# Filler matmuls, a condition held as one row, and a reordered attention schedule in an adaLN transformer block on eight cores

## Chip, cores and metric

The kernel runs on all 8 NeuronCores of one Trainium2 chip, one batch element per core, with no communication between them. The metric is the device time in microseconds (us) of the slowest core, the median of several runs.

## What is computed

```python
mod = silu(c) @ w_ada + b_ada            # c: 256 -> six vectors of 256
h = layernorm(x) * (1 + scale_msa) + shift_msa        # x: 256 tokens x 256
q, k, v = split(h @ w_qkv + b_qkv)                    # 16 heads of 16
h = (softmax(q k^T / 4) v) @ w_proj + b_proj
x = x + h * gate_msa
h = layernorm(x) * (1 + scale_mlp) + shift_mlp
x = x + (gelu(h @ w1 + b1) @ w2 + b2) * gate_mlp      # 256 -> 1024 -> 256
```

Everything is float32, per batch element.

## The kernel before

The order on each engine is written out by hand, and engines meet only at semaphores. An instruction that waits holds back all that stands behind it on its engine.

**Start.** PE runs ten bf16 filler matmuls (line 239, `keep_warm`) while the inputs come. SP issues the loads of `x`, then `wqk`, `wv`, the bias rows, `wgate` 1, `wp`, `wada2`; ACT's queue has `col` (bias columns and the condition copied to all 128 partitions) and the 512 KB of `wada1`. DVE makes the statistics of each half of `x` (L625 to L629), POOL the power -0.5 (L730), DVE the normalised `xn` (L618). The first modulation is four DVE multiply-reduces of 128x256 (L599), one for each half of scale 1 and shift 1, against `silu_row` in all partitions. PE transposes `xn` (L243); ACT and DVE turn the two PSUM banks into `h1` (L539, L645). Then come 16 matmul passes for q and k (L253).

**Attention.** q and k are split in a high and a low float32r piece. For heads 0 to 7, selection matmuls (L267, L271, `stacks`) stack the pieces, and ACT (L511, L515) and DVE (L585) copy them to `q_pad` and `k_stack`; for heads 8 to 15, SP and POOL copy them by DMA (L208, L211, L706, L753). For each pair of heads PE makes the scores once (L311, `scores_max`), DVE takes their maximum over keys (L592), and two small DMAs for each pair (L224) put it into a row of `q_pad`, so that the second product (L327, `scores`) comes out with the maximum subtracted; ACT takes the exponential (L523), PE multiplies by v (L341, `p_v`, four heads at a time), DVE copies the result, PE transposes it back (L354), and DVE divides by the denominators (L610, L612). v (L279) and gate 1 (L285, L288) come on PE between the pairs 2 and 3 of the maxima and ahead of the first `scores`.

**End.** Residual and bias (L359, L363), projection (L366), gate 2 (L285, L288), second layer norm (L673 to L681), transposes (L243), bias of the second layer (L468), `h2` (L564, L684), feed-forward 1 (L488, 32 passes), gelu in a high and a low piece (L572, L574, L691, L693), feed-forward 2 (L498 to L500, 48 passes), gate and sum (L698, L700), output DMA.

Of the kernel before, what the change touches and what calls it, by code (L numbers as in the profile page):

```python
# [16 lines left out]
P = 128  # L17
T = 256
# [22 lines left out]
WARM_INPUTS, WARM_XNT, WARM_H1 = 10, 1, 2  # L41
DX = 16
# [13 lines left out]
def adaln_block(nc, x, cols, rows, wada1_in, wada2_in, wgate_in, wqk_in, wv_in, wp_in, w1_in, w2_in, out):  # L56
    ctx = ExitStack()
    with ctx:
# [10 lines left out]
        col = sb("col", [P, NCOLS + C])  # L69
# [5 lines left out]
        wada1 = sb("wada1", [P, KC, 2, C])  # L75
# [48 lines left out]
        silu_row = sb("silu_row", [P, C])  # L124
        silu_wide = sb("silu_wide", [P, KC, P])
# [8 lines left out]
        B_SELQ, B_SELK = (4, 6, 4, 6), (5, 7, 5, 7)  # L134
        B_S1 = (0, 2)
        B_S2 = (4, 5)
        B_V, B_GATE = 6, (7, 0)
# [20 lines left out]
        def f2_ps(t):  # L158
# [6 lines left out]
        s_wada1 = sems("s_wada1_0 s_wada1_1")  # L165
# [4 lines left out]
        (t_xnT, t_q, t_k, t_sel, t_v, t_gates, t_s1, t_s2, t_pv, t_otok, t_oT, t_proj, t_x2T, t_f1, t_f2) = sems(  # L170
            "t_xnT t_q t_k t_sel t_v t_gates t_s1 t_s2 t_pv t_otok t_oT t_proj t_x2T t_f1 t_f2")
# [4 lines left out]
        (v_warm, v_rows, v_bn1, v_mv1, v_ve1, v_scale, v_silu, v_row, v_xn, v_mod, v_h1, v_q, v_k, v_kst, v_max, v_o, v_rec, v_otok, v_oT,  # L176
         v_bn2, v_mv2, v_ve2, v_xn2, v_h2, v_ghi, v_glo, v_f2g, v_out) = sems(
            "v_warm v_rows v_bn1 v_mv1 v_ve1 v_scale v_silu v_row v_xn v_mod v_h1 v_q v_k v_kst v_max v_o v_rec v_otok v_oT "
            "v_bn2 v_mv2 v_ve2 v_xn2 v_h2 v_ghi v_glo v_f2g v_out")

        (p_const, p_vext, p_rstd1, p_zero, p_ident, p_sel, p_wide, p_ones, p_bias, p_wp, p_w2lo, p_rstd2) = sems(
            "p_const p_vext p_rstd1 p_zero p_ident p_sel p_wide p_ones p_bias p_wp p_w2lo p_rstd2")
# [12 lines left out]
        def _(sp):  # L195
            for t in range(NT):
                sp.dma_start(x_in[:, t, :], x_tok[t]).then_inc(s_x[t], DX)
            for n in range(KC):
                sp.dma_start(wqk[:, n, :, :], wqk_in[:, n, :, :]).then_inc(s_wqk[n], DX)
# [35 lines left out]
        def _(pe):  # L235
# [23 lines left out]
            def stacks(pairs):  # L259

                def rows(p):
                    return slice(2 * D * p, 2 * D * (p + 1))

                for u, hi, lo in ((0, Q0_HI, Q0_LO), (1, Q1_HI, Q1_LO)):
                    for which, src in ((hi, q_hi), (lo, q_lo)):
                        for p in pairs:
                            pe.matmul(halves(B_SELQ[p])[:, u, :], sel[rows(p), which, :], src[rows(p), 0, :],  # L267
                                      start=(which == hi), stop=(which == lo))
                for which, src in ((K_HI, k_hi), (K_LO, k_lo)):
                    for p in pairs:  # L270
                        last = pe.matmul(ps[:, B_SELK[p], 0:T], sel[rows(p), which, :], src[rows(p), 0, :],  # L271
                                         start=(which == K_HI), stop=(which == K_LO))
                        if which == K_LO:
                            last.then_inc(t_sel, 1)
# [16 lines left out]
            def scores_max(p):  # L291
# [4 lines left out]
                else:  # L296
# [3 lines left out]
                    if p < 2:  # L300
                        pe.wait_ge(v_kst, p + 1)
                    else:
                        pe.wait_ge(a_kst, p - 1)
# [11 lines left out]
            def scores(h):  # L315

                p, bank = h // 2, B_S2[h % len(B_S2)]
                if h >= len(B_S2):
                    pe.wait_ge(a_exp, h - len(B_S2) + 1)
                elif h == 0:  # L320
                    pe.wait_ge(a_qst, 3)
                else:
                    pe.wait_ge(a_kst, 1)
# [7 lines left out]
            def p_v(g, t):  # L331

                if t == 0:
# [3 lines left out]
                    else:  # L337
                        pe.wait_ge(a_v, 1)
                        pe.wait_ge(a_gates, 1)
# [54 lines left out]
            stacks((0, 1))  # L394
# [34 lines left out]
            scores(11)  # L429
            scores(12)  # L430
# [6 lines left out]
            scores(15)  # L437
            for t in range(NT):
                residual(t)
            pe.wait_ge(p_bias, 1)  # L440
# [13 lines left out]
            o_tokens(3)  # L454
            pe.wait_ge(v_otok, GROUPS)
            for t in range(NT):
                pe.transpose(ps[:, B_OT1[t], 0:P], o_tok[:, t, P:2 * P], ident[:, :]).then_inc(t_oT, 1)
            pe.wait_ge(a_oT, 2)
# [14 lines left out]
            def f1_free(f):  # L473

                if f >= len(B_F1):
# [345 lines left out]
```

## Time and profile before

| | us |
|---|---|
| median of 3 runs | 72.05 (71.83 to 74.32) |
| the profiled execution | 72.25 |
| its span on the slowest core (core 1) | 70.1 |
| spans of the eight cores | 64.5 to 70.1 |
| PE busy on core 1 | 58.7 (84%) |
| DVE / ACT / POOL busy | 33.9 / 26.0 / 19.5 |

The 2.15 us between 72.25 and 70.1 lie around the span. Each core has its own profile; the page shows the slowest. PE counts as busy in a pass at half clock as well, so the busy share does not tell how fast it goes: the granted clock does. Matmuls with float32 operands are two passes each; float32r ones are one.

### The profile page before, as it was taken

Reading aid. Unit: us, or ns where it says so; the run is one execution under the profiler, and the core shown is the slowest. Engines: PE = TensorE matmul, PEld = TensorE weight load, DVE = VectorE, ACT = ScalarE, POOL = GpSimd, SP = SyncE. Lnnn points to the kernel's source line nnn. Section 1 sums busy time; section 2 is a strip of 40 time slices with the busy share of each in tenths; the row PEclk is TensorE's granted clock in tenths of the full one; section 3 lists DMA queues with packets and bytes.
Section 4 is the critical chain, followed back from the end, with each engine's and each line's share of the span. In section 5 each row is a group of like instructions: output and inputs, shape, how many; then the busy total and the mean of one; then the engine's idle time right before and its main releaser. Section 6 shows DMA issues by size and latency. Waiting matters only on the chain.

```text
span 70.1 us, 946 instructions; the slowest of 8 cores (64.5 to 70.1 us)
## 1 busy us (share of the span) xinstructions
PE 58.7 (84%) x321; PEld 41.7 (59%) x321; DVE 33.9 (48%) x81; ACT 26.0 (37%) x53; POOL 19.5 (28%) x39
## 2 busy tenths in 40 slices
PE   3992709999586999899979997699999999999920
PEld 1320308777466858657556645554657788899910
DVE  2847393052695563966963224265300426662240
ACT  0730030225617117946594564202604247720000
POOL 6965705501940006500000040014996000000000
PEclk9999965559999999999999999985555579999999
DMA  0899999200499500010019999993000000000202
GB/s 2 223 214 304 242 226 298 82 0 0 129 174 128 21 1 1 9 2 1 5 27 277 392 365 301 199 290 106 5 0 0 0 0 0 0 0 0 75 0 75
DMA packets 6534, 7.31 MB, mean 104 GB/s; under 512 B 2721, under 2 KB 3745, under 8 KB 6530
## 3 DMA queue, kind: packets, MB, share of 16 engines
q1 hardware_dynamic: 5394, 5.13, 27.4%
q0 software_dynamic: 704, 1.44, 10.0%
q10 hardware_dynamic: 432, 0.68, 4.0%
q8 instruction: 2, 0.03, 0.2%
q14 instruction: 2, 0.02, 0.1%
HBM read 6.19 MB, written 0.26 MB: 92 GB/s over the span
## 4 chain that ended last, share of the span: by engine, by line
PE 75%; DMA 10%; ACT 5%; DVE 3%; issue 3%; ACTq 1%; DVEq 0%
PE ps L488 14%; DMA wada<-wada_dram 10%; PE ps L253 9%; PE ps L327 8%; PE ps L311 6%; PE ps L341 6%; PE ps L288 4%; PE ps L366 3%; PE ps L468 3%; PE ps L500 3%; PE ps L499 3%; PE ps L498 3%; PE ps L279 3%; PE ps L267 2%; PE ps L285 2%
## 5 line engine op out<-in xcount | busy, mean ns | idle before, releaser
L592 DVE TENSOR_REDUCE neg_max<-ps 128x4 fp32r<-128x1024 f32 x8 | 9.7, 1224 | 5.3 <-PE ps L311 5.3
L523 ACT ACTIVATE probs<-ps 128x512 f32<-128x512 f32 x16 | 8.8, 595 | 3.9 <-PE ps L327 3.4
L488 PE MATMUL ps<-h,w 128*128 128x256 f32 x32 | 9.9, 485 | 0.0
L488 PEld LDWEIGHTS ps<-h,w 128*128 128x128 f32 x32 | 8.0, 253 | 2.2 <-issue 0.7
L253 PE MATMUL ps<-h,wqk 128*128 128x256 f32 x16 | 6.4, 583 | 2.0 <-ACT h L539 2.0
L327 PE MATMUL ps<-q_pad,k_stack 128*128 128x256 f32 x32 | 6.9, 315 | 0.8 <-ACT probs L523 0.7
L253 PEld LDWEIGHTS ps<-h,wqk 128*128 128x128 f32 x16 | 4.8, 310 | 3.6 <-issue 2.4
L311 PE MATMUL ps<-k_stack,q_pad 128*128 128x256 f32 x32 | 5.3, 294 | 1.7 <-ACT k_stack L515 1.0
L693 DVE TENSOR_TENSOR g_lo<-gelu,g_hi 128x256 fp32r<-128x256 f32 x8 | 3.4, 426 | 6.9 <-ACT g_hi L574 6.8
L327 PEld LDWEIGHTS ps<-q_pad,k_stack 128*128 128x128 f32 x32 | 4.6, 188 | 3.1 <-ACT probs L523 2.2
L239 PE MATMUL ps<-warm_in 128*128 128x512 bf16 x13 | 5.4, 573 | 1.2 <-DVE warm_in L620 1.2
L572 ACT ACTIVATE gelu<-ps,col 128x256 f32<-128x256 f32 x8 | 3.8, 474 | 6.1 <-PE ps L488 5.9
L311 PEld LDWEIGHTS ps<-k_stack,q_pad 128*128 128x128 f32 x32 | 4.4, 196 | 2.1 <-ACT q_pad L511 1.2
L710 POOL TENSOR_TENSOR w_lo<-w,w_hi 128x512 fp32r<-128x512 f32 x4 | 5.0, 1267 | 1.0 <-DMA w_hi<-w_dram 1.0
L498 PE MATMUL ps<-w_hi,g_hi 128*128 128x256 f32 x16 | 4.7, 293 | 0.0
L499 PE MATMUL ps<-w_lo,g_hi 128*128 128x256 f32 x16 | 4.5, 281 | 0.0
L500 PE MATMUL ps<-w_hi,g_lo 128*128 128x256 f32 x16 | 4.5, 281 | 0.0
L341 PE MATMUL ps<-probs,v_ext 128*32 128x256 f32 x64 | 4.3, 385 | 0.0
L762 POOL DMA_DIRECT2D w_hi<-w_dram x1 | 0.8, 798 | 12.3 <-DMA w<-w_dram 12.3
L599 DVE CUSTOM_DVE_ANT_0 wada<-wada,silu_row,col 128x256 f32<-128x256 f32 x8 | 3.5, 479 | 1.2 <-DMA wada<-wada_dram 1.2
L239 PEld LDWEIGHTS ps<-warm_in 128*128 128x128 bf16 x13 | 1.6, 133 | 3.4 <-issue 2.2
L243 PE MATMUL ps<-ident,xn 128*128 128x128 f32 x8 | 2.0, 365 | 1.7 <-DVE xn L618 1.6
(103 smaller groups left out, 89.2 us busy)
## 6 DMA issues: line engine op xcount, KB each, us to landing
w<-w_dram SPq DMA_DIRECT2D x2, 1024.0 KB, 7.5
w_hi<-w_dram POOLq DMA_DIRECT2D x1, 1024.0 KB, 7.2
wada<-wada_dram ACTq DMA_DIRECT2D x2, 256.0 KB, 6.3
wqk<-wqk_dram SPq DMA_DIRECT2D x2, 256.0 KB, 6.7
wgate<-wgate_dram SPq DMA_DIRECT2D x2, 256.0 KB, 6.8
wada<-wada_dram SPq DMA_DIRECT2D x1, 512.0 KB, 9.4
x_in<-x_dram SPq DMA_DIRECT2D x2, 128.0 KB, 3.7
wv<-wv_dram SPq DMA_DIRECT2D x1, 256.0 KB, 7.8
```

What stands on the lines that cost most here:

```text
L239: pe.matmul(ps[:, bank, :], warm_in[:, 0:P], warm_in[:, 0:512], start=True, stop=True)
L253: last = pe.matmul(ps[:, bank, 0:T], wqk[:, n, k, cc], h1[:, k, :], start=(k == 0), stop=(k == KC - 1))
L311: last = pe.matmul(halves(B_S1[p % len(B_S1)] + u)[:, t, :], q_pad[:, 2 * p + u, t:T:NT], k_stack[:, p, :], start=True, stop=True)
L327: last = pe.matmul(halves(bank)[:, t, :], k_stack[:, p, P * t:P * (t + 1)], q_pad[:, h, :], start=True, stop=True)
L341: last = pe.matmul(ps[VW * u:VW * (u + 1), B_PV, 0:T], v_ext[:, t, HG * g + u, :], probs[:, (2 * g + u // 2) % 4, u % 2, t, :], start=(t = ...
L488: last = pe.matmul(f1_ps(f), w1_tile(w1, k, f), h2[:, k, :], start=(k == 0), stop=(k == KC - 1))
L498: pe.matmul(f2_ps(t), g_hi[:, f, tt], w2_tile(w2_hi, f), start=False, stop=False)
L499: pe.matmul(f2_ps(t), g_hi[:, f, tt], w2_tile(w2_lo, f), start=False, stop=False)
L500: last = pe.matmul(f2_ps(t), g_lo[:, f, tt], w2_tile(w2_hi, f), start=False, stop=(f == FT - 1))
L523: act.activation(probs[:, p % 4, u, :, :], halves(B_S2[h % len(B_S2)]), ACT.Exp, scale=SCALE).then_inc(a_exp, 1)
L592: dve.tensor_reduce(neg_max[:, 2 * p:2 * p + 2, :], ps[:, bank:bank + 2, :].rearrange("p u (t n) -> p u t n", t=NT), AX.X, ALU.max, negate ...
L710: pool.tensor_tensor(lo[:, c, :], w[:, c, 0:RUN], hi[:, c, 0:RUN].bitcast(F32), ALU.subtract).then_inc(done, 1)
```

## The change

1. **Fillers.** After the transposes of the first norm the fillers (512 columns, bf16) stand in three groups of 2 around the shift matmuls; 3 and 1 are added around the last transposes of the attention output, 4 ahead of the second norm's transposes and 2 after each half of these.
2. **Condition as one row.** `silu` is taken on one partition; one matmul with a row of ones spreads it over the partitions into PSUM. Scale 1 stays two DVE reduces, which read that PSUM bank; shift 1 becomes eight passes of one column on PE with its own weight load on SP ahead of `wqk`. `wada1` (512 KB on ACT's queue) becomes `wscale1` (256 KB there) and `wshift1`; `col` loses its 256 copied columns and a 1 KB row is loaded first. Adding 1 to the scales moves from DVE to POOL.
3. **v and gate 1.** The two halves of v go behind the two groups of stack matmuls, where the copies of the stacks are awaited. Gate 1 goes behind the last maximum, between scores 11 and 12, and its copy on ACT behind exponential 11. k stacks share one bank and are copied in pairs.
4. **Residual** goes between scores 14 and 15; the bias of the second layer goes ahead of the second norm's transposes.

```diff
 WARM_INPUTS, WARM_XNT, WARM_H1 = 10, 1, 2
+WARM_OT, WARM_OT1, WARM_XN2, WARM_X2T = 3, 1, 4, 2
...
             normed_T(xn, 0, B_XNT, t_xnT)
+            pe.wait_ge(p_ones, 1)
+            pe.wait_ge(v_row, 1)
+            pe.matmul(ps[:, B_COND, 0:C], ones[0:1, :], silu_row[0:1, :], start=True, stop=True).then_inc(t_cond, 1)
             keep_warm(WARM_XNT, B_WARM)
             pe.wait_ge(v_xn, 2)
             normed_T(xn, 1, B_XNT, t_xnT)
+            keep_warm(WARM_H1, B_WARM)
+            pe.wait_ge(s_wshift1, DX)
+            pe.wait_ge(v_silu, 1)
+            for c in range(KC):
+                for k in range(KC):
+                    last = pe.matmul(ps[:, B_SHIFT, c:c + 1], wshift1[:, k, P * c:P * (c + 1)], silu2[:, k:k + 1],
+                                     start=(k == 0), stop=(k == KC - 1))
+            last.then_inc(t_shift, 1)
+            keep_warm(WARM_H1, B_WARM)
+            pe.wait_ge(v_mod, 1)
             keep_warm(WARM_H1, B_WARM)
...
-            stacks((0, 1))
+            stacks(0)
+            pe.wait_ge(s_wv, DX)
+            v_tokens(0)
             scores_max(0)
             scores_max(1)
             pe.wait_ge(a_qst, 2)
-            pe.wait_ge(v_kst, 2)
-            stacks((2, 3))
+            stacks(2)
+            v_tokens(1)
             scores_max(2)
-            pe.wait_ge(s_wv, DX)
-            pe.wait_ge(a_qst, 4)
-            v_tokens(0)
-            v_tokens(1)
             scores_max(3)
-            pe.wait_ge(p_wide, 1)
-            pe.wait_ge(p_ones, 1)
-            pe.wait_ge(a_kst, 2)
-            gate(0)
             scores(0)
+            scores(1)
             scores_max(4)
-            scores(1)
             scores(2)
+            scores(3)
             scores_max(5)
-            scores(3)
             scores(4)
             scores(5)
-            scores_max(6)
             p_v(0, 0)
             p_v(0, 1)
+            scores_max(6)
...
             scores(11)
+            pe.wait_ge(v_max, PAIRS)
+            pe.wait_ge(p_wide, 1)
+            gate(0)
             scores(12)
...
             scores(14)
+            pe.wait_ge(a_gates, 1)
+            for t in range(NT):
+                residual(t)
             scores(15)
-            for t in range(NT):
-                residual(t)
...
             o_tokens(3)
+            keep_warm(WARM_OT, B_S2[0])
             pe.wait_ge(v_otok, GROUPS)
...
             gate(1)
             for t in range(NT):
+                pe.matmul(f2_ps(t), ones[0:1, :], row[0:1, R_B2:R_B2 + C], start=True, stop=False)
+            keep_warm(WARM_XN2, B_OT1[1])
+            for t in range(NT):
                 pe.wait_ge(v_xn2, t + 1)
                 normed_T(xn2, t, B_X2T, t_x2T)
-            pe.wait_ge(a_gates, 2)
-            for t in range(NT):
-                pe.matmul(f2_ps(t), ones[0:1, :], row[0:1, R_B2:R_B2 + C], start=True, stop=False)
+                keep_warm(WARM_X2T, B_OT1[1])
...
-            exp(*range(H))
+            exp(*range(12))
+            gate_out(0)
+            exp(*range(12, H))
```

## Rows read from the trace of the kernel before

**Rows 1.** Span and mean granted TensorE clock of cores 1 and 2.
```profile
core 1: 70.1 us, clock 0.878
core 2: 69.4 us, clock 0.899
```

**Rows 2.** The page, part 2: TensorE clock in 40 slices of 1.75 us.
```profile
PEclk9999965559999999999999999985555579999999
```

**Rows 3.** Chain of waits of core 1, start: start us, us, what.
```profile
1.66 7.02 DMA wada<-wada_dram
...
10.56 6.39 PE ps L253 x16
```

**Rows 4.** The chain entries for the q and k projection of cores 6 and 2.
```profile
9.93 3.73 PE ps L253 x16
...
12.23 6.43 PE ps L253 x16
```

**Rows 5.** Timeline of core 1, first norm: start us, us, instruction, idle before.
```profile
5.62 0.43 DVE L625 BATCH_NORM_STATS2 stats<-x_in 128x6 f32<-128x256 f32 x1 [0.95 <-DMA x_in<-x_dram]
7.26 0.41 DVE L618 TENSOR_SCALAR xn<-x_in,mv,rstd 128x256 f32<-128x256 f32 x1
...
8.01 0.59 PE L239 MATMUL ps<-warm_in 128*128 128x512 bf16 x2
```

**Rows 6.** The same in core 2: statistics of the second half of `x`.
```profile
7.03 0.43 DVE L625 BATCH_NORM_STATS2 stats<-x_in 128x6 f32<-128x256 f32 x1 [2.58 <-DMA x_in<-x_dram]
```

**Rows 7.** Chain of core 1, attention.
```profile
22.40 1.77 PE ps L279 x8
...
24.65 0.62 PE ps L285 x2
25.27 1.06 PE ps L288 x4
...
26.45 0.47 PE ps L327 x2
...
30.50 1.00 PE ps L341 x16
```

**Rows 8.** Windows of core 1 at the stack copies: stretch, busy us of each engine, clock, DMA.
```profile
17.84:18.58 0.74, 0.02 (x3) 0.04 (x1) 0.74 (x3) 0.70 (x2) 0.74 (x3) 1.00 0.50 133
20.73:21.68 0.95, 0.01 (x1) 0.04 (x1) 0.95 (x1) 0.95 (x3) 0.00 (x0) 1.00 1.24 106
```

**Rows 9.** DMAs of stacks and maxima on core 1: issue times, then KB and us to landing.
```profile
20.59 1.13 SPq L224 DMA_DIRECT2D q_pad<-neg_max  x2
...
q_pad<-neg_max SPq DMA_DIRECT2D x2, 1.0 KB, 5.0
...
k_stack<-k_lo POOLq DMA_DIRECT2D x1, 128.0 KB, 6.0
```

**Rows 10.** Costs of one exponential and one maximum, core 1 (page, part 5).
```profile
L592 DVE TENSOR_REDUCE neg_max<-ps 128x4 fp32r<-128x1024 f32 x8 | 9.7, 1224 | 5.3 <-PE ps L311 5.3
L523 ACT ACTIVATE probs<-ps 128x512 f32<-128x512 f32 x16 | 8.8, 595 | 3.9 <-PE ps L327 3.4
```

**Rows 11.** A window of core 5 in the attention, columns as in Rows 8.
```profile
19.00:22.00 3.00, 2.52 (x8) 2.29 (x9) 1.71 (x2) 1.14 (x4) 0.00 (x0) 0.56 0.94 83
```

**Rows 12.** Chain of core 1 from the second projection on.
```profile
44.78 1.13 PE ps L366 x4
...
51.44 9.86 PE ps L488 x32
```

**Rows 13.** The chain entries for feed-forward 1 of cores 4 and 2.
```profile
50.20 7.10 PE ps L488 x32
...
51.88 8.79 PE ps L488 x32
```

**Rows 14.** Timeline of core 2: second projection; second norm, both halves.
```profile
46.40 1.13 PE L366 MATMUL ps<-wp,oT 128*128 128x256 f32 x4 [0.35 <-ACT oT L560]
...
49.33 0.99 DVE L681 TENSOR_SCALAR xn<-ps,mv,rstd 128x256 f32<-128x256 f32 x2 [0.91 <-POOL rstd L765]
```

More of the change, by code:

```diff
@@ L53, with adaln_block @@
 Q0_HI, Q0_LO, Q1_HI, Q1_LO, K_HI, K_LO = range(6)
-def adaln_block(nc, x, cols, rows, wada1_in, wada2_in, wgate_in, wqk_in, wv_in, wp_in, w1_in, w2_in, out):
+def adaln_block(nc, x, cols, rows, cond_in, wscale1_in, wshift1_in, wada2_in, wgate_in, wqk_in, wv_in, wp_in, w1_in, w2_in, out):
     ctx = ExitStack()
@@ L74, in adaln_block @@
         sel = sb("sel", [P, 6, P], F32R)
-        wada1 = sb("wada1", [P, KC, 2, C])
+        cond_row = sb("cond_row", [P, C])
+        wscale1 = sb("wscale1", [P, KC, C])
+        wshift1 = sb("wshift1", [P, KC, C])
         wada2 = sb("wada2", [P, KC, 2, C])
@@ L197, in _ @@
                 sp.dma_start(x_in[:, t, :], x_tok[t]).then_inc(s_x[t], DX)
+            sp.dma_start(wshift1[:, :, :], wshift1_in).then_inc(s_wshift1, DX)
             for n in range(KC):
@@ L257, in _, with stacks, q, k @@
             Q_COLS, K_COLS = slice(0, P), slice(P, 2 * P)
-            def stacks(pairs):
+            def stacks(a):
+                def q(p, u, which, src):
+                    return pe.matmul(halves(B_SELQ[p % 2])[:, u, :], sel[rows(p), 2 * u + which, :], src[rows(p), 0, :],
+                                     start=(which == 0), stop=(which == 1))
+                def k(p, which, src):
+                    return pe.matmul(halves(B_SELK)[:, p % 2, :], sel[rows(p), K_HI + which, :], src[rows(p), 0, :],
+                                     start=(which == 0), stop=(which == 1))
                 def rows(p):
                     return slice(2 * D * p, 2 * D * (p + 1))
[L264 to L274, printed above, removed]
+                b = a + 1
+                q(a, 0, 0, q_hi)
+                k(b, 0, k_hi)
+                q(a, 0, 1, q_lo)
+                k(b, 1, k_lo).then_inc(t_selkb, 1)
+                q(a, 1, 0, q_hi)
+                q(b, 0, 0, q_hi)
+                q(a, 1, 1, q_lo).then_inc(t_sel, 1)
+                q(b, 0, 1, q_lo)
+                pe.wait_ge(t_selkb, a // 2 + 1)
+                k(a, 0, k_hi)
+                q(b, 1, 0, q_hi)
+                k(a, 1, k_lo).then_inc(t_selk, 1)
+                q(b, 1, 1, q_lo).then_inc(t_sel, 1)
             def v_tokens(t):
@@ L436, in _ @@
             scores(14)
-            scores(15)
+            pe.wait_ge(a_gates, 1)
             for t in range(NT):
                 residual(t)
+            scores(15)
             pe.wait_ge(p_bias, 1)
@@ L593, in maximum, with adaln @@
                                       AX.X, ALU.max, negate=True).then_inc(v_max, 1)
-            def adaln(w, l, *tiles):
-                for k, n in tiles:
-                    c = 2 * KC * l + KC * n + k
-                    dve.tensor_tensor_reduce(w[:, k, n, :], w[:, k, n, :], silu_row[:, :], op0=ALU.mult, op1=ALU.add, scale=0.5,
-                                             scalar=col[:, BADA + c:BADA + c + 1], accum_out=mod[:, c:c + 1]).then_inc(v_mod, 1)
+            def adaln(w, c, silu):
+                dve.tensor_tensor_reduce(w, w, silu, op0=ALU.mult, op1=ALU.add, scale=0.5,
+                                         scalar=col[:, BADA + c:BADA + c + 1], accum_out=mod[:, c:c + 1]).then_inc(v_mod, 1)
             def o_out(g):
@@ L658, in _ @@
             dve.wait_ge(s_wada2, DX)
-            adaln(wada2, 1, (0, 0), (0, 1))
+            dve.wait_ge(v_row, 2)
+            for n in range(2):
+                adaln(wada2[:, 0, n, :], SCALE2 + KC * n, silu_wide_row[:, :])
             o_out(1)
-            adaln(wada2, 1, (1, 0), (1, 1))
+            for n in range(2):
+                adaln(wada2[:, 1, n, :], SCALE2 + KC * n + 1, silu_wide_row[:, :])
             normalise(0)
@@ L713, in _ @@
             pool.memset(minus_half[:, :], -0.5).then_inc(p_const, 1)
+            pool.memset(ones[:, :], 1.0).then_inc(p_ones, 1)
             pool.memset(ident[:, :], 0.0).then_inc(p_ident, 1)
@@ L737, in _ @@
             pool.tensor_copy(pieces[:, K_LO, 2, :], eye).then_inc(p_sel, 1)
-            pool.memset(ones[0:1, :], 1.0).then_inc(p_ones, 1)
-            pool.wait_ge(p_ones, 1)
             pool.wait_ge(v_silu, 1)
@@ L794 @@
             [b_ada[gate1], b_ada[gate2], np.asarray(L0_cond_b_proj), np.asarray(L0_cond_b2)])[None, :]),
-        "wada1": np.ascontiguousarray(np.stack([k_tiles(w_ada[:, scale1].T), k_tiles(w_ada[:, shift1].T)], 2)),
+        "wscale1": k_tiles(w_ada[:, scale1].T),
+        "wshift1": k_tiles(w_ada[:, shift1]),
         "wada2": np.ascontiguousarray(np.stack([k_tiles(w_ada[:, scale2].T), k_tiles(w_ada[:, shift2].T)], 2)),
```

105 lines of the change are left out of this document (58 added, 47 removed).

## The prediction, on record before the changed kernel ran

> **What bounds the kernel now.** I read the spans and clocks of the cores first. The time is that of the slowest core, 70.1 us, and the profiled execution took 72.25, so 2.15 us lie around the span [rows 1]. The median before, 72.05, is 0.2 below this execution, so a sum made against the execution carries over nearly unchanged. PE is busy 84% of the span, so the second view is its clock: on core 1 it drops to half (1.2 instead of 2.4 GHz) twice, once from about 10 us for four slices and once from about 47 us for six [rows 2]. The third view is the chain of waits, which prices this. The projection for q and k follows a wait for the 512 KB of modulation weights and takes 6.39 us; core 6, whose clock stayed up, does the same 16 passes in 3.73 [rows 3, 4]. Feed-forward 1 takes 9.86 us on core 1, 8.79 on core 2 and 7.10 on core 4, for the same 32 passes [rows 12, 13]. So PE at half clock after idle time is the largest loss: 2.7 us at the start and 1.7 to 2.8 at the end. Core 2's projection is as slow as core 1's [rows 4]; it is the second core that matters.
>
> **Start.** After the change `h1` waits for three things: the transposes, one scale reduce and the shift. The loads: ACT's queue carries 285 KB (256 + 28 + 1) instead of 668, SP's carries `wshift1` behind `x`. Before, 668 KB on ACT's queue had landed at 8.7 us on core 1 [rows 3]. A bit over 40% of that would land by about 5.5 us, and `wshift1` behind `x`'s second half (5.6 us on core 1) by about 7.5. Both are early enough, because another chain is now late: xn's second half is ready at 7.7 us [rows 5], about 2.1 us behind the landing of `x`. PE has by then done the first transposes and the new row matmul (two passes with one row, 0.62 us with their switch, the price of the same shape in gate 1 [rows 7]), then one filler of 0.22 (two in a row end 0.59 after the first starts, so a second costs 0.2 [rows 5]). So the second transposes start at about 8.5 and end at 8.75, two fillers 9.2, then the eight shift passes. No row shows a one-column pass. Its weight load is of the ordinary 128x128 kind; from below I take 0.11 us each (half of a warm two-pass matmul's 0.22, from 3.73/16 [rows 4]), from above 0.25. That is 0.9 to 2.0 us. I take 0.9 to 1.0, since nothing streams behind the loads. Then PSUM to DVE 0.3, the small DVE operation 0.15, ACT's `h1` 0.57 plus 0.14: PE begins the projection at about 11.2 on core 1 against 10.56 [rows 3]. The four fillers after the shift (0.86) fit in this wait. So on every core the projection starts some 5.6 us after `x`'s second half lands. Core 1 loses 0.65; core 2, where it lands at 7.03 [rows 6], would start at 12.6 against 12.23 [rows 4] and loses 0.4. The weights' wait goes, and a PE and DVE chain as long takes its place. POOL's larger `ones`, the scale addition, DVE's small silu and its 0.4 us copy of the row lie in waits for `x` or for the first q; were that cover gone, each would cost its 0.15 to 0.4.
>
> The Trainium skill (DMA: Bandwidth & Descriptors, section on queues, rings and completion order) says that each DMA engine takes turns, packet by packet, between the queues that have work. By that rule a shorter ACT queue also gives SP's queue its turns sooner, `x` lands earlier on a core like core 2, and the sum would be up to about 0.5 us lower.
>
> What the start gains is the clock. PE's idle stretch of 2 to 4 us ahead of the projection is now mostly filled. If the clock stays up, the projection takes 3.73 instead of 6.4: minus 2.7 us on cores 1 and 2 [rows 3, 4].
>
> **Attention, up to the first exponential.** I count from S, the start of the stacks (16.95 on core 1). The two waits for stack copies, 0.74 and 0.95 us of nothing on PE [rows 8], take the two halves of v (1.77 together [rows 7]). Walking the new order gives: stacks S+0.95, half of v 1.85, two maxima 2.8, stacks 3.8, half of v 4.7, maxima of pairs 2 and 3 at 5.8. Before, v, maxima and gate 1 (1.68 [rows 7]) filled PE until scores 0 at 26.45, that is S+9.5. The question is whether scores 0 can start at 5.8. It waits for the DMAs of pair 0's maxima. They are issued at 20.59 to 21.7 on core 1 and take 5.0 us to land, because they stand among the stack copies, of which the last, the low piece of k, takes 6.0 [rows 9]. They land at about 26.1, S+9.2, hardly before scores 0 ran. Nothing in the change makes them earlier. So **v and gate 1 are taken out of a place where they were nearly free**: PE will stand idle from about S+5.8 to S+9.4, some 3.6 us, and the first exponential comes at most 0.1 us sooner.
>
> **Attention, the rest.** Gate 1's 1.68 us now stands between scores 11 and 12. The walk with 0.12 us for a scores pass, 0.615 for an exponential, 1.2 for a maximum and 1.0 for four heads of P·V [rows 7, 10] gives scores 11 at S+17.6, gate 1 to 19.3, its copy on ACT ahead of exponential 12 at 19.95, exponential 15 to 23.5 and the second projection at S+27.9, against 44.78 - 16.95 = 27.85 before [rows 12]. Part of gate 1 is absorbed by PE's old waits for exponentials, the rest takes up what the v halves saved. Residual ahead of scores 15 is neutral: P·V of the last group comes after residual, bias and transposes in either order. POOL's scaling of `wp` (2 us) starts after gate 1's copy and is done some 3 us before its use; w1's load on SP follows the last maximum as before. Sum: 0 us, between -1.5 (if the maxima's DMAs landed at S+6) and +0.5.
>
> But **a new idle stretch of 3.6 us** is of the length after which the clock fell at the start. On core 5 it fell here even before the change, to a mean of 0.56 for 3 us [rows 11]. I expect it to fall on most cores. The same walk at half clock from S+9.4 is late by 1.0 us if it lasts 3.4 us and 1.6 if 5 us, since the exponentials set part of the pace; low stretches in the row last four to six slices of 1.75 us, with PE less busy in them [rows 2]. I take +1.3, from 0 to 2.5.
>
> **End**, from the second projection, Q. The 3 and 1 fillers (0.65 and 0.22 us) fit into the 1.3 us or so in which PE waits for DVE and ACT ahead of Q, of which they fill less than 0.9. Projection 1.06 and gate 2 1.68 bring PE to Q+2.75. The bias is four one-row passes of 256 columns; gate 1's four passes of 256 columns took 1.06 [rows 7], which brings PE to 3.8, and the four fillers to 4.7. The normalised halves are there at 49.33 to 50.3 on core 2, with the transposes starting 0.6 after the first begins, Q+3.5 [rows 14]. So the transposes are held back 1.2 us. With two fillers between and two behind, `h2` is ready at Q+6.55, where core 2, whose Q is 46.4, starts feed-forward 1 at Q+5.5 [rows 13, 14] and core 1 at Q+6.66 with half the clock [rows 12]. The bias was partly hidden behind `h2` before, so moving it gives back little. **Over-filled by about 1.1 us**, bought against 1.7 (core 2: 8.79 to 7.10) or 2.8 us (core 1: 9.86 to 7.10) if the clock stays up [rows 12, 13]. Net -0.55 on core 2, -2.85 on core 1, and about +1.1 on a core like 4, which has nothing to win.
>
> **Sum.** Core 2: 69.4 + 0.4 - 2.7 + 0 + 1.3 - 0.55 = 67.9 us. Core 1: 70.1 + 0.65 - 2.65 + 0 + 1.3 - 2.85 = 66.6. The slowest is then 67.9, and with 2.15 around it **70.1 us**, 2.7% under the median of 72.05. The measurement tells about 2%.
>
> **Rivals.**
> A. *The clock stays up everywhere*, also through the idle stretch in the attention: 67.9 - 1.3 + 2.15 = 68.8 us. For it: core 1's clock stood at 1.00 through the two waits of rows 8. Against: those are under 1 us each. Chance 0.12.
> B. *The maxima's DMAs don't bind*, because they land sooner with less beside them: another 1.5 us off, 67.3 us. Against: their 5.0 us stand beside stack copies that haven't changed [rows 9]. Chance 0.08.
> C. *The fillers don't hold the clock at the start* on at least one of eight cores. The one-row and one-column passes are thin work, and core 1's clock fell in spite of three fillers there [rows 2, 5]. That core keeps 6.4 us for the projection, and the slowest is 67.9 + 2.7 = 70.6 less what it has in hand, about 70: 71.8 us. Chance 0.22.
> D. *Slower:* one mechanism, PE's clock in the new idle stretch. It stays low for 6 to 7 us and more (+2.5), and the later fillers delay the second norm (+1.1) without keeping feed-forward 1 fast (no gain), on a core that also keeps the slow projection: core 2 gives 69.4 + 0.4 + 2.5 + 1.1 = 73.4, so 75.5 us; with the projection fast it is 72.8. It decides once the low clock costs over 2 us more than the two ends give back. Chance 0.13, at about 74.
> E. *The chain in the first norm is longer than I price it* (shift passes at 0.25 us, +1.1): 71.2 us, inside the range; its chance is part of the forecast's.
>
> **Chances.** Forecast with E 0.45, A 0.12, B 0.08, C 0.22, D 0.13. Faster by over 2% means under 70.6: A, B and two thirds of the forecast, 0.51. Slower by over 2% is over 73.5: 0.13 of D. The rest, 0.36, is within 2%. The range from 67.4 to 73.0 leaves out B's lower part and D.
>
> **What would show it.** Right: scores 0 stays near S+9.4 with PE idle over 3 us ahead of it, and the clock row has a low stretch there and not at the start; first exponential to second projection unchanged or longer; the fillers ahead of the second norm's transposes end about 1 us after the normalised half is there. Wrong: scores 0 at S+6 to 7, a half clock in the projection, shift passes much over 0.11 us, or feed-forward 1 over 7.2 us.

## The result, and the profile after

| | before | after |
|---|---|---|
| median, us | 71.94 (71.46 to 74.32, 4 runs) | 75.03 (74.78 to 75.16, 4 runs) |
| ratio, 95% interval | | 1.044 [1.036, 1.052] |
| profiled execution | 72.25 | 74.78 |
| span of the slowest core | 70.1 (core 1) | 72.5 (core 1) |
| fastest core | 64.5 | 69.3 |

The change makes the kernel 4.4% slower, where 2.7% faster was forecast with 73.0 as the upper end. What lies around the span is 2.3 us, as before. In some executions the cores of one die show a lower clock than the others: the medians of this table count them, while the ratio and the times given with the experiments leave them out, with the number of executions left in brackets. By that count the kernel before takes 71.83 (3) and the changed one 74.97 (3). The argument rests on stages of cores in the profiled execution, which repeat far better.

Spans and clocks of the cores after the change (compare [rows 1]). No core is below 69.3 us, although the fastest was at 64.5:

```profile
core 0: 69.3 us, clock 0.923
core 1: 72.5 us, clock 0.972
core 2: 70.7 us, clock 0.902
```

To see where it went I cut each core's span at five starts: projection, stacks (S), scores 0, second projection (Q), feed-forward 1. All from the timelines, in us, lowest to highest of eight cores:

| stage | before | after |
|---|---|---|
| statistics of `x`'s second half to projection | 3.8 to 7.4 | 8.0 to 9.6 |
| projection | 3.9 to 6.5 | 4.1 to 5.2 |
| stacks to scores 0 | 9.4 to 10.6 | 9.6 to 9.7 |
| scores 0 to second projection | 18.3 to 18.5 | 19.9 to 21.7 |
| second projection to feed-forward 1 | 5.4, cores 1 and 3 6.6 and 5.9 | 6.62 on all |
| feed-forward 1 to feed-forward 2 | 6.8 on two, 8.5 on five, 9.6 on core 1 | 6.79 on all |

**Start.** The chain of waits of core 1 (start, duration, what; answers to [rows 3, 5]):

```profile
1.26 4.05 DMA col<-cols_dram
...
6.61 0.25 POOL col L770
6.86 0.56 POOL rstd L773
...
7.43 0.42 DVE xn L652
...
7.99 0.66 PE ps L249 x2
8.65 1.15 PE ps L394 x2
9.80 0.54 PE ps L245
10.34 0.43 PE ps L249 x2
10.77 0.85 PE ps L245 x2
11.62 1.50 PE ps L403 x8
13.12 1.73 PE ps L245 x4
14.85 4.73 PE ps L259 x16
```

In the elided lines POOL copies the identity in four pieces (L766), from 5.37 to 6.44. L249 are the transposes, L394 the matmul with the condition's row, L403 the shift passes, L245 fillers, L259 the projection. Read the fillers: four take 1.73 us, 0.43 each, twice the 0.22 of [rows 5]. So this whole chain runs at 1.2 GHz, not only the projection behind it. Core 1 had never left that level: its ten first fillers already take 0.43 each, and no fall is recorded ahead of the projection. On the seven other cores the first transposes still run at full clock and the clock falls behind them (PE's timeline, core 1, then core 0):

```profile
1.19 4.45 PE L245 MATMUL ps<-warm_in 128*128 128x512 bf16 x10 [1.19 <-DVE warm_in L654]
```

```profile
6.87 0.41 PE L249 MATMUL ps<-ident,xn 128*128 128x128 f32 x2 [1.96 <-DVE xn L652]
```

The granted clock by stretch on core 0 (busy PE, weight loads, DVE, ACT and POOL with counts, granted clock, DMA share, GB/s) shows the fall:

```profile
6.00:8.00 2.00, 1.13 (x4) 0.50 (x4) 0.83 (x2) 0.00 (x0) 2.00 (x9) 0.86 1.00 237
8.00:10.00 2.00, 2.00 (x8) 1.23 (x7) 0.49 (x2) 0.00 (x0) 1.68 (x3) 0.50 1.10 207
```

**Attention.** PE of core 1 waits 3.4 us for the DMA of pair 0's maxima, and 3.3 to 3.5 on the other cores. Waits of PE (total, times, longest), then three lines of its chain (compare [rows 7, 9]):

```profile
PE ps L344 <- DMA q_pad<-neg_max: 3.7, 2, 3.4
```

```profile
23.99 5.01 DMA q_pad<-neg_max
...
29.14 0.71 PE ps L344 x4
...
37.26 3.63 DMA q_pad<-neg_max
```

Scores 0 starts at 29.14, that is S+9.6, with v and gate 1 no longer in front of it. Then, on core 2, six microseconds at half clock (columns as above):

```profile
27.00:30.00 3.00, 2.58 (x12) 2.61 (x13) 0.49 (x1) 1.16 (x3) 0.00 (x0) 0.50 0.07 6
30.00:33.00 3.00, 3.00 (x22) 2.32 (x25) 1.96 (x2) 2.10 (x4) 0.00 (x0) 0.50 0.05 1
```

**End.** Chain of core 1 from the second projection on (compare [rows 12, 14]):

```profile
50.00 1.13 PE ps L382 x4
51.13 0.62 PE ps L302 x2
51.76 1.06 PE ps L305 x4
52.82 1.06 PE ps L493 x4
53.87 0.97 PE ps L245 x4
54.84 0.22 PE ps L249 x2
55.06 0.43 PE ps L245 x2
...
56.62 3.48 PE ps L520 x15
```

PE never waits between the second projection and the transposes (L249), and feed-forward 1 starts 6.62 us after the start of the second projection on every core. It then takes 6.79 us everywhere: the clock stays up, and core 1's 2.8 us and the 1.7 us of five cores come back.

### The profile page after: what moved, and what is told of

It is laid out like the page before. It is cut to its first block, busy times and chain, and to the rows that moved or that the text cites. A ratio compares the mean times of both kernels' runs of the same rounds, so it can differ in the third digit from the quotient of the medians.

```text
span 72.5 us, 995 instructions; the slowest of 8 cores (69.3 to 72.5 us)
## 1 busy us (share of the span) xinstructions
PE 61.6 (85%) x347; PEld 43.4 (60%) x347; DVE 33.2 (46%) x77; ACT 25.9 (36%) x52; POOL 19.6 (27%) x40
## 4 chain that ended last, share of the span: by engine, by line
PE 66%; DMA 18%; DVE 6%; POOL 2%; issue 2%; SPq 1%; ACTq 1%; ACT 1%; DVEq 0%; POOLq 0%
DMA q_pad<-neg_max 12%; PE ps L520 10%; PE ps L245 7%; PE ps L259 7%; DMA col<-cols_dram 6%; PE ps L344 5%; PE ps L357 5%; PE ps L328 4%; DVE neg_max L628 3%; PE ps L382 3%; PE ps L532 3%; PE ps L531 3%; PE ps L530 3%; PE ps L249 2%; PE ps L403 2%
## 5 line engine op out<-in xcount | busy, mean ns | idle before, releaser
L245 PE MATMUL ps<-warm_in 128*128 128x512 bf16 x29 | 11.4, 525 | 1.2 <-DVE warm_in L654 1.2
L344 PEld LDWEIGHTS ps<-q_pad,k_stack 128*128 128x128 f32 x32 | 5.1, 209 | 5.5 <-issue 4.3
L520 PE MATMUL ps<-h,w 128*128 128x256 f32 x32 | 7.1, 381 | 0.5 <-DVE h L724 0.5
L520 PEld LDWEIGHTS ps<-h,w 128*128 128x128 f32 x32 | 6.0, 190 | 1.7 <-issue 0.9
L245 PEld LDWEIGHTS ps<-warm_in 128*128 128x128 bf16 x29 | 3.5, 128 | 5.4 <-issue 3.7
L798 POOL TENSOR_TENSOR bias_row<-row,gates 1x256 f32<-1x256 f32 x1 | 0.7, 721 | 18.5 <-ACT gates L560 18.5
L259 PE MATMUL ps<-h,wqk 128*128 128x256 f32 x16 | 4.9, 478 | 0.0
L357 PE MATMUL ps<-probs,v_ext 128*32 128x256 f32 x64 | 4.9, 428 | 0.0
L259 PEld LDWEIGHTS ps<-h,wqk 128*128 128x128 f32 x16 | 4.1, 258 | 1.1 <-issue 0.3
L249 PE MATMUL ps<-ident,xn 128*128 128x128 f32 x8 | 2.1, 350 | 2.4 <-DVE xn L652 2.4
L746 POOL DMA_DIRECT2D q_pad<-q_hi x2 | 1.3, 636 | 9.0 <-ACT q_hi L539 9.0
```

Of the source, the lines that this page charges most:

```text
L245: pe.matmul(ps[:, bank, :], warm_in[:, 0:P], warm_in[:, 0:512], start=True, stop=True)
L259: last = pe.matmul(ps[:, bank, 0:T], wqk[:, n, k, cc], h1[:, k, :], start=(k == 0), stop=(k == KC - 1))
L344: last = pe.matmul(halves(bank)[:, t, :], k_stack[:, p, P * t:P * (t + 1)], q_pad[:, h, :], start=True, stop=True)
L357: last = pe.matmul(ps[VW * u:VW * (u + 1), B_PV, 0:T], v_ext[:, t, HG * g + u, :], probs[:, (2 * g + u // 2) % 4, u % 2, t, :], start=(t = ...
L520: last = pe.matmul(f1_ps(f), w1_tile(w1, k, f), h2[:, k, :], start=(k == 0), stop=(k == KC - 1))
```

## The experiments

Twelve kernels ran. First, each part of the change undone by itself; then parts of it on top of the kernel before; then fillers that take the two suspected low stretches away. "P" is the start of the projection, "mid" the time from scores 0 to the second projection.

**1. The first norm as before, the rest of the change kept.**

```diff
-            pe.matmul(ps[:, B_COND, 0:C], ones[0:1, :], silu_row[0:1, :], ...)
-            (shift passes, wshift1, cond row; fillers around them)
+            adaln(wada1[:, kk, n, :], KC * n + kk, silu_row[:, :])   # four, as before
```

> The first norm and its modulation as before the change (wada1 whole on ACT's queue, col with the condition in all partitions, four DVE reduces, three fillers), everything else as changed. In the changed kernel core 1's projection for q and k starts at 14.85 us and the stacks at 19.57, against 10.56 and 16.95 before. Theory (the chain of transposes, row matmul, fillers and shift passes on PE at half clock costs more than the weight wait that it replaced): 1.0 to 2.0 us under the changed kernel's 75.0, so 73.0 to 74.0. Rival (the start is a draw, as forecast, and the loss is all in the attention): 75.0 within 0.4. Second rival (the fillers bought a faster projection worth more than they cost): 75.8 or more.

72.43 us (3), a little under the 73.0 to 74.0 expected; the kernel before beside it 71.07 (1). P is 9.7 to 12.0, that is 4 to 7 us behind `x`, mid 19.8 to 20.9, feed-forward 1 6.79. Undoing the start takes back 2.5 us against the changed kernel, and leaves 1.4 over the kernel before on the same chip: more than half of the 3.1 us that the change lost.

**2. The attention order as before.**

```diff
-            stacks(0); v_tokens(0); ... gate(0) behind the maxima
+            stacks((0, 1)); ... v and gate(0) ahead of scores(0)
```

> The attention order, its banks and its copies as before (v and gate 1 between pairs 2 and 3 of the maxima and ahead of the first scores, k stacks copied one by one, residual behind scores 15); start and end as changed. Theory (v and gate 1 were taken out of the wait for the DMAs of pair 0's maxima, gate 1 now costs its 1.68 us, and the 3.4 us of idle PE cost about another 1 us of half clock): stacks to second projection back from about 30.2 to 27.9 us, total 2.3 to 2.8 us under 75.0, so 72.2 to 72.7. Rival (the loss in this stretch comes from slow landings of the later maxima, which another order does not change): 74.3 or more.

72.15 us (1), 2.8 under the changed kernel, as expected. Mid is back at 18.3 to 18.5 on all cores. On four cores scores 0 is at S+9.3 to S+9.7, with v and gate 1 again in front of it: there they cost nothing. On the other four it is at S+10.4 to S+10.7, and the clock is why: on core 1 it falls to 0.50 from 24 to 26 us, behind the two waits for stack copies of 0.73 and 1.00 us, and the passes of v (L285) take 1.3 us more than on core 3 (cores 1 and 3):

```profile
24.28 3.26 PE L285 MATMUL ps<-wv,h 128*128 128x256 f32 x8
```

```profile
22.46 1.94 PE L285 MATMUL ps<-wv,h 128*128 128x256 f32 x8
```

**3. The end as before.**

```diff
-WARM_OT, WARM_OT1, WARM_XN2, WARM_X2T = 3, 1, 4, 2
+WARM_OT, WARM_OT1, WARM_XN2, WARM_X2T = 0, 0, 0, 0
+            (bias of the second layer behind the transposes)
```

> The end as before (no fillers from the last P.V on, bias of the second layer behind the second norm's transposes), start and attention as changed. Theory (the fillers and the bias hold the transposes back by 1.1 us but keep the clock up in feed-forward 1, worth 1.7 us): the second projection to the end of feed-forward 1 goes from 13.8 us to 14.2 on a core whose clock falls and to 12.5 on one whose clock does not; slowest core 0.4 to 0.6 us longer, so 75.4 to 75.6. Rival (the clock would have stayed up without them after this attention): 1.1 us shorter, 73.9.

No execution is left to give a time by. The stages: feed-forward 1 starts at Q+5.41, 1.2 sooner, on all but core 1, and takes 6.82 on five cores, 7.3 on two and 9.61 on core 1, which is the slowest with 74.0. So the 1.2 us of overfilling and the 2.8 of the clock on one core are both real, and here the second is the one that reaches the maximum over cores. On five cores the rival held: their clock stays up without these fillers.

**4. Gate 1 alone back in front of scores 0**, in another bank.

```diff
             scores_max(3)
+            pe.wait_ge(p_wide, 1)
+            gate(0)
             scores(0)
```

> One part alone: gate 1 and its copy on ACT back ahead of the first scores (in bank 6), v halves and all else as changed. Theory (the place is nearly free, since PE waits there 3.4 us for the DMAs of pair 0's maxima): the idle stretch ahead of scores 0 shrinks to 1.7 us, scores 0 stays 9.5 us after the stacks, scores 11 to 12 loses 1.7 us of PE, and the clock falls less or later: 1.2 to 2.7 us under 75.0, so 72.3 to 73.8. Rival (exponentials and the maxima's landings set the pace of the stretch, so the gate was hidden between scores 11 and 12 as well): 75.0 within 0.4.

72.43 us (1), 2.5 under the changed kernel, inside the 72.3 to 73.8 expected; one execution proves little. The stages say more: scores 0 stays at S+9.6 to S+9.7 with 1.7 us more work in front of it, and PE still waits 1.7 us there for pair 0's DMA. Mid is 18.8 on six cores, whose clock stays at 1.00 through it, against 19.9 to 21.7; on cores 1 and 7, where the granted clock is 0.50 from 29 to 31 us, it is 20.0 and 20.3. On all eight PE now waits about 1.2 us for a maximum's DMA ahead of scores 12, the place that gate 1 left (core 3):

```profile
35.34 0.47 PE L344 MATMUL ps<-q_pad,k_stack 128*128 128x256 f32 x2 [1.19 <-DMA q_pad<-neg_max]
```

**5. The changed kernel without the four fillers behind the shift passes.**

```diff
             last.then_inc(t_shift, 1)
-            keep_warm(WARM_H1, B_WARM)
-            pe.wait_ge(v_mod, 1)
-            keep_warm(WARM_H1, B_WARM)
```

> The changed kernel without the four fillers behind the shift passes. There these four take 1.73 us at half clock and end after h1 is ready (14.0 us on core 1, projection from 14.85). Theory (they lie on the chain and hold the projection back by 0.7 us): projection starts 0.6 to 0.9 us earlier against the landing of x, total 0.6 to 0.8 under 75.0. Rival (they keep or bring the full clock in the projection, which takes 4.1 to 5.2 us with them): projection 1 us and more longer, total 75.0 or above.

74.74 us (4), ratio to before 1.049 [1.035, 1.063]: the rival held, not the 0.6 to 0.8 us of gain. P comes 1 us sooner behind `x` (7.0 to 9.0), and the projection takes 5.1 to 6.5 instead of 4.1 to 5.2. In the changed kernel these fillers end 0.7 us after `h1` is ready, and the projection behind them is shorter by about what they cost; removing them is worth nothing.

**6. The kernel before with only the end of the change.**

```diff
+WARM_OT, WARM_OT1, WARM_XN2, WARM_X2T = 3, 1, 4, 2
+            (bias of the second layer ahead of the transposes)
```

> The kernel before with only the end of the change: 3, 1, 4, 2 and 2 fillers and the bias ahead of the second norm's transposes. Theory (transposes 1.2 us late, feed-forward 1 at full clock in 6.8 us to its last start on every core instead of 8.5 on five cores and 9.6 on one): second projection to feed-forward 2 on core 2 from 13.9 to 13.4 us; slowest core 0.5 to 1.5 us shorter, total 0.5 to 1.5 us under the kernel before. Rival (the clock falls as before): 1.2 us over it.

71.33 us (9), ratio 0.999 [0.993, 1.005], where 0.5 to 1.5 us of gain were expected. All eight cores have feed-forward 1 in 6.79 us, starting at Q+6.62. Cores that had a slow feed-forward gain 0.5; the slowest core of a run is now one with a late projection (P 12.2, span 68.8).

**7. The same end without the fillers that hold the transposes up.** The expectation says two fillers behind the transposes; the kernel that ran has three.

```diff
-            keep_warm(WARM_XN2, B_OT1[1])               # 4
-                keep_warm(WARM_X2T, B_OT1[1])           # 2 behind each half
+            keep_warm(WARM_X2T, B_OT1[1])               # 3 behind both
```

> The kernel before with a trimmed end: 3 and 1 fillers at the last transposes of the attention output, bias ahead of the second norm's transposes, no filler ahead of or between them, 2 behind them (while h2 is awaited). Theory (only fillers longer than the wait cost): feed-forward 1 starts 5.2 to 5.5 us after the second projection instead of 6.6, its clock stays up, total 1.0 to 1.3 us under the run with the whole end of the change, 1.8 to 2.6 under the kernel before. Rival (the four fillers ahead of the transposes are what holds the clock): feed-forward 1 at 8.5 us on some cores, no gain against the whole end.

70.41 us (3), ratio 0.986 [0.968, 1.004]: 0.9 under experiment 6, and not clear of noise against the kernel before, where 1.8 to 2.6 us were expected. Its chain on core 1, where the transposes (L247) follow the bias (L470) directly and feed-forward 1 (L497) starts at Q+5.38:

```profile
47.09 1.13 PE ps L370 x4
...
49.91 1.06 PE ps L470 x4
50.97 0.60 PE ps L247 x4
...
52.47 7.14 PE ps L497 x32
```

Feed-forward 1 takes 6.79 us on all cores without the eight fillers: three in the wait for `h2`, with the 3 and 1 ahead of the second projection, are enough.

**8. The row form with a shorter chain**, old attention order, end of experiment 7.

```diff
+            pe.matmul(... row matmul ...)               # among the first fillers, ahead of the transposes
+            pool: rstd 0 ahead of the identity, scale addition last
+            dve: both scale reduces ahead of the shift
-            4 fillers behind the shift, 2 ahead of it
+            2 fillers behind the shift
```

> The condition as one row kept, its chain shortened: the row matmul stands among the first fillers, ahead of the transposes; the power for the first half of x stands ahead of the identity on POOL, the scale addition behind both; both scale reduces ahead of the shift; 2 fillers behind the shift instead of 4 and none ahead of it; attention as before; end trimmed as above with 3 fillers for 2 in neither place. Theory (the row loads less, x lands 1 to 2 us sooner, and only the length of PE's chain spoilt it): projection starts at 10 to 11 us on every core against 9.7 to 12.2 before and 11.9 to 14.6 changed, total 68 to 70. Rival (the eight shift passes and the half clock alone make the row form slower than the weight wait): projection from 12 us on, total above the trimmed end alone.

68.58 us (3), ratio 0.962 [0.948, 0.976], inside the 68 to 70 expected. P is 5.0 to 6.4 us behind `x`. But the projection still takes 4.8 to 6.6. On seven cores the clock falls behind gaps of 0.2 to 0.8 us between these short pieces. Core 4 has no gap over 0.2 us and is at half clock from its first filler on; its shift passes take twice the 0.8 us of a core at full clock:

```profile
8.06 1.71 PE L392 MATMUL ps<-silu,wshift 128*128 128x1 f32 x8
```

So gaps explain seven cores, and ten fillers that did not raise the clock the eighth.

**9. The changed kernel with 14 fillers in the wait ahead of scores 0.**

```diff
             scores_max(3)
+            keep_warm(14, B_GATE[1])
             scores(0)
```

> The changed kernel with 14 fillers (3.0 us at full clock) between the maxima of pair 3 and scores 0, where PE is idle for 3.3 to 3.7 us on every core and the clock then falls for about 4 us. Theory 'low clock': from scores 0 to the second projection takes 19.9 to 21.65 us instead of 18.3 to a good part because PE is at half clock there; with the clock held this stretch falls to about 18.8 (18.3 plus the part of gate 1 that no wait absorbs), scores 0 stays at S+9.6, and the time falls by about 1.2 to 73.8. Rival 'gate 1': its 1.7 us between scores 11 and 12 are the whole loss; then the stretch stays at 19.9 and more with the clock at full, and the time stays at 75.0.

72.98 us (2); before beside it 71.57 (4), ratio 1.023 [1.009, 1.036]. The clock is 1.00 in this stretch on core 2 (compare the fence of the changed kernel above):

```profile
27.00:30.00 3.00, 3.00 (x24) 2.31 (x24) 1.87 (x2) 2.58 (x5) 0.00 (x0) 1.00 0.05 1
30.00:33.00 3.00, 3.00 (x31) 2.18 (x30) 1.83 (x3) 1.69 (x4) 0.00 (x0) 1.00 0.10 1
```

Mid is 19.0 to 19.7, on average of the eight cores 19.34, against 20.62 in the changed kernel and 18.3 to 18.5 with the old order. So the 2.3 us split: **1.3 us are the low clock, 1.0 is the order** (18.8 was expected for mid, so the order costs more than thought). On core 0 the chain there is PE without a gap; gate 1 (L302, L305) is 1.68 us of it:

```profile
35.15 0.62 PE ps L302 x2
35.78 1.06 PE ps L305 x4
```

In the kernel before, PE waited for exponentials twice between scores 0 and 12 (timeline of core 0, the wait in brackets), 0.7 us in all:

```profile
31.14 0.51 PE L327 MATMUL ps<-q_pad,k_stack 128*128 128x256 f32 x2 [0.21 <-ACT probs L523]
...
37.35 0.51 PE L327 MATMUL ps<-q_pad,k_stack 128*128 128x256 f32 x2 [0.45 <-ACT probs L523]
```

1.68 less about 0.7 would be the whole 1.0, but experiment 4 says otherwise. With gate 1 in front and the clock at full its six cores have a mid of 18.8, so gate 1 between scores 11 and 12 costs 19.34 - 18.8, about 0.55 us: the rest of it fills the 1.2 us in which PE waits there for a maximum's DMA. The other 0.45 us are between 18.8 and the 18.3 of the old order; they stay without gate 1 and belong to the rest of the new order. In the profiled run core 7 stands out with 74.7 us: its gate 2 waited for weights whose load took 11.7 us there; nothing of that is in the other stages.

**10. The changed kernel with 16 instead of 10 fillers ahead of the first transposes.**

```diff
-WARM_INPUTS, WARM_XNT, WARM_H1 = 10, 1, 2
+WARM_INPUTS, WARM_XNT, WARM_H1 = 16, 1, 2
```

> The changed kernel with 16 instead of 10 fillers ahead of the first transposes, which end near 5.6 us while xn's first half comes at 6.7 to 8.0. Theory 'the chain of the first norm runs at half clock because of this idle time': with it filled, the passes between the first transposes and the projection (row matmul, shift passes, ten fillers: 4.8 us at half clock on cores 1 and 0) take about 2.9 at full clock, and the projection starts 1.5 to 2 us earlier; the time falls to 73.3. Rival: the thin passes (one row, one column) themselves let the clock fall, so that the shift passes still take 1.50 and the projection starts where it did; the time stays at 75.0.

70.03 us (3), ratio to before 0.981 [0.968, 0.994], where the changed kernel had 1.044; 73.3 was expected. One number turns the change from slower to a little faster. The projection takes 3.62 us on all eight cores. The chain of core 1, to be read against the one above:

```profile
7.45 0.41 PE ps L249 x2
7.86 0.62 PE ps L394 x2
...
9.46 0.80 PE ps L403 x8
...
11.27 3.69 PE ps L259 x16
```

From the first transposes to the projection it is 3.8 us on all eight cores, instead of 6.9 on core 1 and 5.2 to 6.3 on the others, with the same instructions in it. The sixteen fillers take 5.3 to 6.3 us in all, so by 0.43 and 0.22 us each some 9 to 13 of them run at half clock, an estimate. The thin passes do not let the clock fall: on core 0 everything from the first transposes at 7.4 us to the end of the projection runs at full clock, the shift passes among them:

```profile
8.00:10.00 2.00, 2.00 (x16) 1.46 (x14) 0.49 (x2) 0.00 (x0) 1.38 (x3) 1.00 1.06 236
```

**11. Experiment 8 with its gaps filled.**

```diff
-WARM_INPUTS, WARM_XNT = 10, 1;  2 fillers behind the shift
+WARM_INPUTS, WARM_XNT = 12, 2;  4 fillers behind the shift
```

> The kernel with the shortened start (68.7 us) with 12 fillers first, 2 between the transposes and 4 behind the shift, where PE still idles 0.4 to 0.8 us at three places and its projection takes 4.8 to 6.6 us. If these waits make the clock fall, the projection comes back to 4.0 on most cores and the time falls by 1 us to 67.7; if the fillers only delay the chain, the projection starts 0.3 to 0.5 us later at no gain and it takes 69.1.

66.49 us (1; all four executions are within 66.4 to 67.9); before beside it 71.57 (4), and 67.7 was expected. It is the fastest kernel here, 6 to 7% under before. P is 5.0 to 5.8 behind `x`, not later than in experiment 8, the projection 3.62 on every core. Clock row of its slowest core, and spans:

```profile
PEclk9999999999999999999999999999999999999999
```

```profile
core 3: 63.6 us, clock 0.973
...
core 7: 64.3 us, clock 1.000
```

Cores 3, 4 and 6 stand at 0.973: their clock still falls once, behind the waits for stack copies, as in experiment 2, and scores 0 is at S+10.4 to S+10.7 there.

**12. The kernel before with fillers, without the row form and the new order.**

```diff
-WARM_INPUTS, WARM_XNT, WARM_H1 = 10, 1, 2
+WARM_INPUTS, WARM_XNT, WARM_H1 = 14, 2, 8      # and the end of experiment 7
```

> The kernel before with 14 fillers first, 2 between the transposes and 8 behind them, where it waits for the 512 KB of modulation weights, and with the shortened end. Nothing of the row form and nothing of the new attention order. Theory 'the clock is the whole gain, the row form adds nothing': the projection takes 3.62 us on all cores, the slowest start of 12.2 sets the rest (12.2 + 3.6 + 9.65 + 18.35 + 5.4 + 6.8 + 9.1 = 65.1) and the time is 67.5 or less, no more than 0.5 over the 67.2 of the kernel with the shortened row chain. Rival 'the row form is worth its own gain': the landing of the weights, up to 7.4 us behind x's second half, still sets the start and lets the clock fall on the cores where it is late; the slowest core stays at 67 and the time at 69.3.

68.20 us (1; the other three are at 69.4 to 69.8); before beside it 71.66 (3). The rival holds: five cores are at 63.2 to 66.0 and six projections at 3.55 to 3.62. But the statistics of `x` come at any time from 5.3 to 7.4 us. On cores 1 and 5 they come early, and PE still waits 2.3 and 2.0 us ahead of the projection, because the modulation weights land late; on cores 2 and 6 `x` is late, and the fillers are too few. Core 2, the slowest with 67.6, PE's timeline:

```profile
9.03 0.66 PE L247 MATMUL ps<-ident,xn 128*128 128x128 f32 x2 [2.86 <-DVE xn L625]
...
10.77 3.62 PE L243 MATMUL ps<-warm_in 128*128 128x512 bf16 x8
```

In the wait of 2.9 us the clock fell, the eight fillers took 0.43 each, and P came at 14.2. Fillers and the shortened end are worth 3.5 us here, one execution against three. The kernel of experiment 11, which adds the shortened row form, is 5.1 under the kernel before on its own chip, so another 1.6 faster; by the medians over all executions it is 2.2.

## Why the prediction was wrong

**The sum, term by term, on core 1** (forecast 66.6, measured 72.5):

| term | forecast | measured | off by |
|---|---|---|---|
| projection starts | 11.2 | 14.85 | +3.65 |
| projection takes | 3.73 | 4.73 | +1.0 |
| stacks to second projection | 27.85 + 1.3 | 30.4 | +1.3 |
| to feed-forward 1 and the rest | | | about 0 |

**The step that failed first is the clock on the chain ahead of the projection.** The prediction priced every pass of the new chain (row matmul, shift passes, fillers) at full clock and said that PE's idle stretch "is now mostly filled". It looked at the stretch behind the transposes. The one ahead of them stayed: PE waits 2.35 us on core 1 and 1.3 on core 6 for `xn`, and the work that the change puts on the path right behind it, 3.8 us long at full clock, took 6.9 on core 1. Before, the path ran through the load of the weights there, and the low clock touched little of it until the projection. How a core came to the half clock differs. On seven cores it fell while this chain ran, 7.4 us after the start on core 0; on core 1 the ten first fillers had not raised it at all. Experiment 10, which changes nothing but the number of fillers ahead of the wait, mends both. At full clock the working was good: experiment 10 starts the projection at 11.27 on core 1, where 11.2 was forecast, with shift passes of 0.1 us each. In the changed kernel the same chain took 1.4 to 3.0 us more, most on core 1, and on that core the 1.0 us of the projection comes on top. "The four fillers after the shift fit in this wait" failed with it: they need 1.73 us instead of 0.86 and overrun `h1`, which ACT has ready at 14.0, by 0.7.

**Rival C was the right mechanism with too small a price.** It had the clock fall at the start on at least one core and counted only the slow projection, 2.7 us on one core, for 71.8 us (its own 70 with 2.15 around it is 72.2). The clock was low on all eight, and the chain in front of the projection, itself on PE, was 1.4 to 3.0 us longer. Its chance of 0.22 and its price both missed that the change had lengthened what runs at the low clock. Rival D gave a time near the measured one, 75.5 us, by another mechanism: its 2.5 us of low clock in the attention were 1.3, and the later fillers did keep feed-forward 1 fast. That its number fits is luck.

**`x` did land sooner, and it was of no use.** Its second half's statistics are at 3.9 to 5.1 us against 4.6 to 7.0. The Trainium skill (DMA: Bandwidth & Descriptors, section on queues, rings and completion order) says that each DMA engine takes turns between the queues that have work; the landing agrees with it. The gain that was tied to it, 0.5 us, did not follow. The prediction had put POOL's scale addition into the waits for `x`, and that is the reason: with `x` early, the first norm hangs on `col`, then four copies of the identity, the scale addition (0.25) and the power (0.56) on POOL, as in the chain of core 1 above. So also at full clock P is 6.6 to 7.4 us behind `x` (experiment 10), where 5.6 was forecast. Experiment 11, with the power ahead of the identity, the addition last and the row matmul out of the chain, has 5.0 to 5.8.

**Attention: two steps right, one wrong.** Scores 0 was forecast at S+9.4 with some 3.6 us of new idle time: S+9.6, and 3.3 to 3.5. Experiments 2 and 4 show that v and gate 1 were free where they stood, on cores at full clock. The low clock behind it was put at 1.3 us; experiment 9 measures 1.3. What failed is "the rest takes up what the v halves saved". The v halves saved nothing, because scores 0 did not move, which the prediction itself had found a paragraph earlier. The new order costs 1.0 us at full clock, where 0 was forecast with +0.5 as its upper bound: about 0.55 of it are gate 1 between scores 11 and 12, and about 0.45 the rest of the order (experiments 4 and 9).

**End: right.** Feed-forward 1 was forecast at Q+6.55 and 7.10 us (6.79 to feed-forward 2's start, which the chain counts as 7.14); it is Q+6.62 on all cores. The over-filling was put at 1.1; experiments 3 and 7 give 1.2. Whether a core pays or gains depends on its clock before, as the three prices of the prediction said.

**What stays open.** Why the new order without gate 1 in it is still 0.45 us over the old one isn't shown; PE waits 1.2 us there for a maximum's DMA, and no run tells why that lands when it does. With the new order scores 0 is at S+9.6 to S+9.7 in the changed kernel, but at S+10.2 to S+10.5 on four cores of experiment 10, with PE idle for 4 us: there the DMAs of pair 0's maxima do land later, and what delays them wasn't tried. And why ten fillers raise the clock on seven cores of the changed kernel and not on core 1 stays open.

## What to carry to other kernels

Before work is moved to PE to save a transfer, look at what PE does right ahead of it: if it waits there, price the moved work at the clock that follows such waits in the trace, and put fillers into that wait first; here six more fillers, 0.9 us longer in all on core 1, turned 4.4% slower into 1.9% faster. Work in front of an instruction that waits for a DMA is free up to the landing, so taking it away needs a place where it is free as well; add up the waits at the new place before calling it hidden. And an over-long row of fillers costs its surplus on every core, while a lost clock costs on some: trim fillers until the wait ends them.

## What the runs showed of the hardware

- The clock row reads full up to its first change. On core 1 of the changed kernel it shows 9 and the stretches read 1.00 through the start, while the fillers take 0.43 us each instead of 0.22. Durations of a known pass show the half clock where the row does not.
- Ten fillers from 1.2 us on did not raise the clock on every core: on core 1 of the changed kernel and core 4 of experiment 8 PE was still at half clock when the projection began, at 14.9 and 10.8 us.
- Behind gaps of 0.2 to 0.8 us in a stretch of short pieces the clock fell on seven cores (experiment 8), and with more fillers there it stayed up on all (experiment 11). Behind the waits for stack copies, 0.73 and 1.00 us, it fell on four cores of experiment 2 and on four it did not. But eight one-column passes with weight loads, 0.80 us, did not make it fall (experiment 10).
- The DMAs of 1 KB for the maxima land in 1.9 us at best, and the median of a core's sixteen is 2.2 to 3.1 us in the changed kernel. On four cores of the changed kernel one of them takes 3.6 to 4.3 with DMA nearly idle, as in the chain of core 1 at 37.26; on core 1 PE waits 0.3 us for it ahead of scores 12.
